# Depthwise convolution with all remaining taps on VectorE, evictions on ScalarE and two buffers of xs; long convolution with four buffers of x

## The chip, the cores and the metric

The kernel is one program on one core of a Trainium2 chip. It is judged by device microseconds of a whole execution. Besides the median of several plain runs there is one execution with the hardware profiler on, from which all rows below come.

## The reference, cut to what matters

The program is a stack of four residual layers on x of 16 x 1024 tokens by 256 channels: windowed attention, an MLP with weights and activations rounded to FP4, a state-space layer, and a ternary MLP. The change lies in the state-space layer alone, in what follows (x and z are the halves of a projection to 1024 channels; 512 channels go through the convolutions):

```
xz = einsum('bld,ed->bel', layernorm(h), W_in);  x, z = split(xz, 2, axis=1)
x = silu(depthwise_conv(pad(x, 3 on the left), conv_w, 4 taps) + conv_b)
y = irfft(rfft(x, 2L) * rfft(k, 2L))[..., :L] + x * D        # long causal convolution, L = 1024
y = y * silu(z);  h = h + einsum('bhl,dh->bld', y, W_out)
```

## The kernel before, in words

Seven phases run one after the other, with a barrier of all engines between them: tables of the state-space kernel, attention, FP4 MLP, `conv_phase`, `long_conv_phase`, gate, ternary MLP. Each engine has its own instruction stream, written out by hand; semaphores order the engines. A step is a turn of the loop of an engine; the engines work on different steps at once.

`conv_phase` takes the 16384 tokens in 32 steps of 512 tokens (`SUPERS`, `SUPER`), each in 4 token tiles (`ST`) and 4 channel tiles of 128 (`CT`). For the tokens of step c: SP loads them (`load`), VectorE makes mean and variance, GpSimd raises the variance to the power -1/2 (`norm`), VectorE normalizes (`normed`), TensorE transposes (`transpose_x`). ScalarE copies the transposed tile rounded to fp32r (`high`), VectorE subtracts to get the rest (`low`). TensorE multiplies each channel tile by the split weights, six matmuls of 512 columns (`project`). ScalarE copies the result to `ci` and writes the last tap with its bias to `ca` (`conv_input`). GpSimd multiplies by the first tap into `ct` and adds that to `ca` (`first_tap`, lines 1530 and 1534). VectorE adds taps 1 and 2 (`tap`, line 1577). ScalarE applies SiLU (`silu`, line 1481), TensorE transposes back (`back`), and VectorE (token tiles 0 and 2) and ScalarE (1 and 3) copy from PSUM to `xo` (`out`, lines 1584 and 1488). After two steps ScalarE's queue stores `xo`, 2 MB, to `xs` (`store`, line 1494); there is one `xo`, so the first copies of the next pair wait until that store has landed. In step a, TensorE runs `back` of a - 1 and `project` of a + 1 by halves, and then the transposes of a + 2.

`long_conv_phase` takes the 512 channels in 32 groups of 16. For group i SP loads x (`load_x`, line 1995), the tables B and C, and a block of Toeplitz columns (`load_toeplitz`, line 2004), each into two buffers. ScalarE reorders x by channel into `xc`, of which there are four (`by_channel`, line 2093). TensorE makes the state of each segment (line 2046), VectorE scans the states, TensorE multiplies by the Toeplitz block (`inside`, line 2057) and by C and the scanned states (`across`, line 2069). ScalarE and VectorE copy half of the result each to `yo` (lines 2119 and 2192), and SP stores it to `ys` (line 2025). In SP's order of step i come: the load of x for group i + 2, the loads of B, C and Toeplitz for it (each behind the wait for its buffer), then the store of group i behind the waits for both copies.

Of the kernel before, what the change touches and what calls it, by code (L numbers as in the profile page):

```python
# [1315 lines left out]
def conv_phase(nc, x2, winT, conv_w, conv_b, ident_d, xs):  # L1316


    with semaphores(nc) as new_semaphore, ExitStack() as ctx:
# [43 lines left out]
        s_t0m = sem("first_tap_products")  # L1363
        s_t0 = sem("first_tap_added")
# [3 lines left out]
        s_xo = [sem(f"xs_ready{b}") for b in range(2)]  # L1368
        s_st = sem("stored")
# [7 lines left out]
        def steps(eng, step):  # L1377
            pipeline(eng, SUPERS, 4, 4, step)

# [5 lines left out]
        @block.sync  # L1385
        def _(sp):
            sp.dma_start(ident[:], ident_d).then_inc(s_w, 16)
            sp.dma_start(stage[:], winT.rearrange("(t p) e -> p t e", p=P)[:, :, 0:S4]).then_inc(s_w, 16)
            sp.dma_start(cw[:], conv_w.rearrange("(t p) j -> p t j", p=P)).then_inc(s_w, 16)
            sp.dma_start(cb[:], conv_b.rearrange("(t p) -> p t", p=P), allow_slow_non_contiguous=True).then_inc(s_w, 16)  # L1390

            def load(c, p):
                sp.dma_start(xl[:, p], x_s[bass.ds(c, 1)].rearrange("o p t d -> p (o t) d")).then_inc(s_xl[p], 16)
            load(0, 0)
            load(1, 1)
            for c in (2, 3):
                sp.wait_ge(s_xn, c - 1)
                load(c, c % 2)

            def step(a, p, turn):  # L1400
                if exists(a + 4):
                    sp.wait_ge(s_xn, a + 3)
                    load(a + 4, p)
            steps(sp, step)

        @block.tensor
        def _(pe):
# [25 lines left out]
            def back(i, token_tiles):  # L1433

                pe.wait_ge(s_sx, i * CT + CT)
                for t in token_tiles:
                    if not (before(i, 1) and t < 2):
                        pe.wait_ge(s_xo[t % 2], i * (ST // 2) + t // 2)
# [20 lines left out]
        def _(act):  # L1459
# [16 lines left out]
            def silu(i, p):  # L1476
# [7 lines left out]
            def out(i, p, turn, t):  # L1484
                act.wait_ge(s_bt, i * ST + t + 1)
                if t == 1 and p == 0:
                    act.wait_ge(s_st, turn * 16)
                nc.scalar.copy(xo[:, :, p, t, :],
                               ps[:, 6 + t % 2, :].rearrange("p (g c) -> p g c", c=GH)).then_inc(s_xo[1], 1)

            def store(turn):
                for b in range(2):
                    act.wait_ge(s_xo[b], turn * ST + ST)
                act.dma_start(o_s[bass.ds(turn, 1)].rearrange("o p g n -> p (o g) n"),
                              xo[:].rearrange("p g b t c -> p g (b t c)")).then_inc(s_st, 16)
# [6 lines left out]
            def step(a, p, turn):  # L1502
# [10 lines left out]
            steps(act, step)  # L1513
            for t in (1, 3):
                out(SUPERS - 1, 1, SUPERS // 2 - 1, t)
            store(SUPERS // 2 - 1)
            act.wait_ge(s_st, 16 * (SUPERS // 2))

        @block.gpsimd
        def _(pool):  # L1520
# [3 lines left out]
            def first_tap(c, p, turn):  # L1524

                for m in range(CT):
                    pool.wait_ge(s_ci, c * CT + m + 1)
                    if m == 0 and p == 1:
                        pool.wait_ge(s_hd, turn + 1)
                    nc.gpsimd.tensor_tensor(ct[:, m, :], ci[:, p, m, 0:SUPER],  # L1530
                                            cw[:, m, 0:1].to_broadcast([P, SUPER]), ALU.mult).then_inc(s_t0m, 1)
                for m in range(CT):
                    pool.wait_ge(s_t0m, c * CT + m + 1)
                    nc.gpsimd.tensor_tensor(ca[:, p, m, :], ca[:, p, m, :], ct[:, m, :], ALU.add).then_inc(s_t0, 1)
                pool.wait_ge(s_t0, c * CT + CT)

            for c in range(3):
                norm(c)
            first_tap(0, 0, 0)

            def step(a, p, turn):
                if exists(a + 1):
                    first_tap(a + 1, 1 - p, turn + p)
                if exists(a + 3):
                    norm(a + 3)
# [3 lines left out]
        def _(dve):  # L1549
# [21 lines left out]

            def tap(i, p, a, m):
# [7 lines left out]
            def out(i, p, turn, t):  # L1580
                dve.wait_ge(s_bt, i * ST + t + 1)
                if t == 0 and p == 0:
                    dve.wait_ge(s_st, turn * 16)
                nc.vector.tensor_copy(xo[:, :, p, t, :],
                                      ps[:, 6 + t % 2, :].rearrange("p (g c) -> p g c", c=GH)).then_inc(s_xo[0], 1)
# [10 lines left out]
            def step(a, p, turn):  # L1596
# [6 lines left out]
                for b in (1, 2):  # L1603
                    if exists(a - 1):
                        out(a - 1, 1 - p, turn - 1 + p, 2 * (b - 1))
                    for m in range(CT):
                        tap(a, p, b, m)
# [5 lines left out]
            for t in (0, 2):  # L1613
                out(SUPERS - 1, 1, SUPERS // 2 - 1, t)
# [309 lines left out]
def long_conv_phase(nc, xs, ident_d, mode_mask_d, prm_d, kpad, btab, ctab, ys):  # L1924
# [3 lines left out]
    with semaphores(nc) as new_semaphore, ExitStack() as ctx:  # L1928
# [14 lines left out]
        xg = sb("xg", [P, 2, SEGS, GH])  # L1943
# [13 lines left out]
        s_x = [sem(f"x_loaded{b}") for b in range(2)]  # L1957
# [19 lines left out]
        def steps(eng, step):  # L1977

            for i in range(XB):
                step(i, i, i // 2)  # L1980
            with eng.Fori(0, G // XB - 2) as j:
                for n in range(XB):
                    step(j * XB + (XB + n), n, j * (XB // 2) + (XB + n) // 2)
            for i in range(G - XB, G):
                step(i, i % XB, i // 2)
# [4 lines left out]
        def _(sp):  # L1990
# [3 lines left out]
            def load_x(i, p):  # L1994
                sp.dma_start(xg[:, p], xs[bass.ds(i, 1)].rearrange("o p s c -> p (o s) c")).then_inc(s_x[p], 16)
# [10 lines left out]
            for i in range(2):  # L2006
# [3 lines left out]
                load_toeplitz(i, i)  # L2010

            def step(i, n, turn):
# [15 lines left out]
            for b in range(2):  # L2028
                sp.wait_ge(s_st[b], 16 * (G // 2))

        @block.tensor
        def _(pe):
# [43 lines left out]
            def step(i, n, turn):  # L2076
# [7 lines left out]
        def _(act):  # L2084
            def by_channel(c, n, turn):

                p = n % 2
                act.wait_ge(s_x[p], turn * 16 + 16)
# [3 lines left out]
                for h in range(2):  # L2092
                    nc.scalar.copy(xc[:, n % XB, 8 * h:8 * h + 8], xg[:, p, :, 8 * h:8 * h + 8].rearrange("p s c -> p c s")).then_inc(s_xc, 1)
# [17 lines left out]
            def step(i, n, turn):  # L2111
                p = n % 2
                if exists(i + 2):
                    by_channel(i + 2, n + 2, turn + 1)
# [5 lines left out]
                if exists(i + 2):  # L2120
                    spread_c(i + 2, n, turn + 1)
            steps(act, step)

        @block.gpsimd
        def _(pool):
# [16 lines left out]
            def step(i, n, turn):  # L2142
# [5 lines left out]
        def _(dve):  # L2148
# [37 lines left out]
            def step(i, n, turn):  # L2186
# [643 lines left out]
```

## Time and profile before

| | us |
|---|---|
| three runs, median (lowest to highest) | 5060.72 (5057.64 to 5261.17) |
| the profiled execution | 5052.98 |
| its span | 5051.2 |
| of that, 3050 to 3635: convolution phase | 585 |
| of that, 3635 to 4045: long convolution phase | 410 |

Busy shares over the whole span are TensorE 84%, VectorE 72%, ScalarE 48%, GpSimd 35%; they are means over phases with different limits. The times of a phase's bounds are read from its first and last instructions, to some 5 us.

### The profile page before, as it was taken

The numbers are of one execution on the slowest core, as the hardware profiler recorded it, in microseconds if no ns is written. First come the engines' busy times: TensorE is split into PE (matmuls) and PEld (weight loads), VectorE is DVE, ScalarE is ACT, GpSimd is POOL, SyncE is SP. The second block draws the span as 40 slices with busy tenths as digits, with TensorE's granted clock in tenths as the row PEclk, the third lists the DMA queues.
The fourth block names the chain that finished last, engine by engine and source line by source line (L and its number), as shares of the span: only waits on it lengthen the run. The fifth ranks groups of instructions, "written<-read, shape, count | busy, mean of one in ns | idle before, by whom it ended". The sixth has DMA issues, their size and how long they took to land. (4 is left out here: it accounts for less than half of the span.)

```text
span 5051.2 us, 96259 instructions
## 1 busy us (share of the span) xinstructions
PE 4248.3 (84%) x32171; PEld 3479.5 (69%) x32171; DVE 3611.8 (72%) x7137; ACT 2403.7 (48%) x4093; POOL 1769.2 (35%) x1446
## 2 busy tenths in 40 slices
PE   2699999999999976888888885666567689969998
PEld 0466666666666645888888884455455579958897
DVE  7667776777776758999999987888644466646665
ACT  2366666666666643433434333555445434424432
POOL 0122222222222211222222225666400044538887
PEclk9999999999999987999999997777688989989999
DMA  1111000000000010111111112332488767633222
GB/s 57 54 33 32 28 31 32 30 32 32 32 28 32 30 44 30 44 49 44 44 49 44 50 38 64 96 96 83 125 274 277 257 201 220 215 103 100 94 98 67
DMA packets 464283, 415.11 MB, mean 82 GB/s; under 512 B 21169, under 2 KB 454577, under 8 KB 455857
## 3 DMA queue, kind: packets, MB, share of 16 engines
q1 hardware_dynamic: 398384, 380.15, 23.6%
q10 hardware_dynamic: 65792, 33.56, 2.2%
q8 instruction: 66, 1.08, 0.1%
q14 instruction: 41, 0.33, 0.0%
HBM read 269.19 MB, written 143.39 MB: 82 GB/s over the span
## 5 line engine op out<-in xcount | busy, mean ns | idle before, releaser
L654 DVE TENSOR_REDUCE at_negmax<-at_ps 128x2 f32<-128x512 f32 x1024 | 701.1, 685 | 170.0 <-PE at_ps L436 163.1
L560 ACT ACTIVATE at_probs<-at_ps 128x512 f32<-128x512 f32 x1024 | 613.3, 600 | 412.1 <-PE at_ps L442 403.7
L436 PE MATMUL at_ps<-at_ks,at_qs 64*128 64x256 f32 x2048 | 509.8, 329 | 3.1 <-DVE at_negmax L654 2.4
L442 PE MATMUL at_ps<-at_qs,at_ks 64*128 64x256 f32 x2048 | 508.5, 329 | 1.0 <-ACT at_probs L560 0.9
L2676 POOL TENSOR_TENSOR tm_g_lo<-tm_ge,tm_g_hi 128x512 fp32r<-128x512 f32 x256 | 422.9, 1689 | 73.8 <-DVE tm_g_hi L2720 73.8
L1049 ACT ACTIVATE fp_sg<-fp_ps 128x352 f32<-128x352 f32 x256 | 119.2, 466 | 615.0 <-PE fp_ps L964 615.0
L436 PEld LDWEIGHTS at_ps<-at_ks,at_qs 64*128 64x128 f32 x2048 | 301.0, 184 | 155.4 <-issue 36.6
L590 POOL TENSOR_TENSOR at_vaug<-at_vf,at_bv_row 128x512 f32<-128x512 f32 x64 | 82.2, 1284 | 860.6 <-PE at_ps L476 860.6
L1095 POOL TENSOR_TENSOR fp_xq<-fp_s,fp_nsc 128x512 f32<-128x512 f32 x64 | 68.1, 1064 | 783.0 <-DVE fp_s L1246 783.0
L308 PE MATMUL at_ps<-at_qk_hi,at_select 128*128 128x256 f32 x1024 | 317.4, 332 | 3.7 <-ACT at_ks L545 1.6
L2653 ACT ACTIVATE tm_ge<-tm_ps,tm_b1c 128x512 f32<-128x512 f32 x256 | 176.5, 689 | 293.3 <-PE tm_ps L2612 293.3
L476 PE MATMUL at_ps<-at_probs,at_vaug 128*32 128x256 f32 x4096 | 314.8, 390 | 0.7 <-ACT at_probs L560 0.7
L442 PEld LDWEIGHTS at_ps<-at_qs,at_ks 64*128 64x128 f32 x2048 | 300.7, 185 | 5.2 <-ACT at_probs L560 3.1
L964 PE MATMUL fp_ps<-fp_gu_hi,fp_xT_hi 128*128 128x352 f32 x1024 | 279.6, 357 | 6.9 <-DVE fp_hx L1256 5.5
L308 PEld LDWEIGHTS at_ps<-at_qk_hi,at_select 128*128 128x128 f32 x1024 | 191.5, 187 | 124.6 <-issue 77.5
L1577 DVE SCALAR_TENSOR_TENSOR cv_ca<-cv_ci,cv_cw,cv_ca 128x512 f32<-128x512 f32 x256 | 272.8, 1126 | 0.0
L2625 PE MATMUL tm_ps<-tm_w_t,tm_g_hi 128*128 128x256 f32 x1024 | 255.1, 290 | 18.1 <-DVE tm_y L2732 18.1
L964 PE MATMUL fp_ps<-fp_gu_hi,fp_xT_lo 128*128 128x352 f32 x1024 | 270.0, 348 | 0.0
L964 PE MATMUL fp_ps<-fp_gu_lo,fp_xT_hi 128*128 128x352 f32 x1024 | 266.5, 344 | 0.0
L309 PE MATMUL at_ps<-at_qk_lo,at_select 128*128 128x256 f32 x1024 | 262.4, 278 | 0.0
L2625 PE MATMUL tm_ps<-tm_w_t,tm_g_lo 128*128 128x256 f32 x1024 | 249.8, 284 | 0.0
L974 PE MATMUL fp_ps<-fp_ident,fp_hq 128*128 128x128 f32 x768 | 119.2, 297 | 134.8 <-DVE fp_hT_lo L1261 134.8
(326 smaller groups left out, 12039.7 us busy)
## 6 DMA issues: line engine op xcount, KB each, us to landing
xs<-cv_xo ACTq DMA_DIRECT2D x16, 2048.0 KB, 8.7
lc_xg<-xs SPq DMA_DIRECT2D x32, 1024.0 KB, 6.7
lc_toep<-kpad SPq DMA_DIRECT2D x32, 1024.0 KB, 6.1
ys<-lc_yo SPq DMA_DIRECT2D x32, 1024.0 KB, 4.7
gt_yl<-ys SPq DMA_DIRECT2D x128, 256.0 KB, 4.6
at_xl<-in_L_attn_x_dram SPq DMA_DIRECT2D x64, 256.0 KB, 2.7
at_xr<-in_L_attn_x_dram SPq DMA_DIRECT2D x64, 256.0 KB, 2.9
x<-at_y SPq DMA_DIRECT2D x64, 256.0 KB, 2.2
```

What stands on the lines that cost most here:

```text
L308: mm(out, select[:, 8 * n + u % 4, :], qk_hi[:, n, u // 4, :], start=True, stop=False)
L309: last = mm(out, select[:, 8 * n + 4 + u % 4, :], qk_lo[:, n, u // 4, :], start=False, stop=True)
L436: return mm(ps[:, h % 2, q * CHUNK:q * CHUNK + CHUNK], qs[rows, p, h // 2, q * P:q * P + P], ks[rows, p, h // 2, :], start=True, stop=True)
L442: return mm(ps[:, 2 + n % 2, t * CHUNK:t * CHUNK + CHUNK], ks[rows, p, h // 2, t * P:t * P + P], qs[rows, p, h // 2, :], start=True, stop= ...
L476: last = mm(ps[32 * j:32 * j + VCOLS, 4 + g // 2, (g % 2) * CHUNK:(g % 2) * CHUNK + CHUNK], vaug[:, p, t, h, :], probs[:, (h ^ 1) % RING, ...
L560: nc.scalar.activation(probs[:, s % RING].rearrange("p t n -> p (t n)"), ps[:, 2 + s % 2, :], ACT.Exp).then_inc(s_exp, 1)
L654: v.tensor_reduce(negmax[:, h, :], ps[:, h % 2, :].rearrange("p (q k) -> p q k", q=QT), AX.X, ALU.max, negate=True).then_inc(s_max, 1)
L964: last = mm(ps[:, 2 * f + n, 0:FH], l[:, p, k, t * P:t * P + P], r[:, k, n, f * FH:f * FH + FH], start=(a == 0 and k == 0), stop=(a == 2 a ...
L1577: nc.vector.scalar_tensor_tensor(ca[:, p, m, :], ci[:, p, m, a:a + SUPER], cw[:, m, a:a + 1], ca[:, p, m, :], ALU.mult, ALU.add).then_inc( ...
L2625: last = mm(ps[:, 6 + t // 2, (t % 2) * DIM:(t % 2) * DIM + DIM], l[:, k, t * P:t * P + P], w2[:, k, :], start=(k == 0 and a == 0 and t % ...
L2653: nc.scalar.activation(ge[:, p, m, :], ps[:, 2 + m % 4, :], ACT.Gelu, bias=b1c[:, m:m + 1]).then_inc(s_ge, 1)
L2676: nc.gpsimd.tensor_tensor(g_lo[:, m, :], ge[:, p, m, :], g_hi[:, m, :].bitcast(F32), ALU.subtract).then_inc(s_lo, 1)
```

## The change

In `conv_phase` GpSimd's first tap goes: its eight instructions per step, the tile `ct` and their semaphores. VectorE runs taps 0, 1 and 2 itself, two channel tiles at a time. All four copies to `xo` are ScalarE's. `xo` has two buffers, stored by SP rather than from ScalarE's queue. TensorE runs each half of `project` before the half of `back`; ScalarE takes SiLU in two halves, the second behind `high`. Since a buffer of `xo` comes round after four steps, the loops of SP and ScalarE are unrolled by four (`pair_steps`).

In `long_conv_phase` `xg` has four buffers; SP loads x four groups ahead. The store of `yo` moves from SP to ScalarE's queue, behind the spreading of C.

The diff, cut to its core:

```diff
@@ conv_phase
-        ct = sb("ct", [P, CT, SUPER])
...
-        xo = sb("xo", [P, GROUPS, 2, ST, GH])
+        xo = sb("xo", [P, 2, GROUPS, 2, ST, GH])
...
+        def pair_steps(eng, step):
+
+            for i in range(4):
+                step(i, i % 2, i // 2, i // 2 % 2, i // 4)
+            with eng.Fori(0, (SUPERS - 8) // 4) as j:
+                for n in range(4, 8):
+                    step(j * 4 + n, n % 2, j * 2 + n // 2, n // 2 % 2, j + 1)
...
@@ sync
-            def step(a, p, turn):
+            def store(turn, b):
+                sp.wait_ge(s_xo, turn * (2 * ST) + 2 * ST)
+                sp.dma_start(o_s[bass.ds(turn, 1)].rearrange("o p g n -> p (o g) n"),
+                             xo[:, b].rearrange("p g b t c -> p g (b t c)")).then_inc(s_st[b], 16)
+
+            def step(a, p, turn, b, q):
                 if exists(a + 4):
                     sp.wait_ge(s_xn, a + 3)
                     load(a + 4, p)
-            steps(sp, step)
+                if p == 0 and exists(a - 1):
+                    store(turn - 1, 1 - b)
+            pair_steps(sp, step)
...
@@ tensor
                 for half in ((0, 1), (2, 3)):
+                    if exists(a + 1):
+                        project(a + 1, half)
                     if exists(a - 1):
                         back(a - 1, half)
-                    if exists(a + 1):
-                        project(a + 1, half)
@@ scalar
-                for t, half in ((1, (0, 1)), (3, (2, 3))):
-                    if exists(a - 1):
-                        out(a - 1, 1 - p, turn - 1 + p, t)
-                    if exists(a + 1):
-                        conv_input(a + 1, 1 - p, turn + p, half)
-                silu(a, p)
+            def step(a, p, turn, b, q):
+                last_b, last_q = (b, q) if p else (1 - b, q - 1 + b)
+                if exists(a + 1):
+                    conv_input(a + 1, 1 - p, turn + p, (0, 1))
+                if exists(a - 1):
+                    for t in (0, 1):
+                        out(a - 1, 1 - p, last_b, last_q, t)
+                if exists(a + 1):
+                    conv_input(a + 1, 1 - p, turn + p, (2, 3))
+                silu(a, p, (0, 1))
+                if exists(a - 1):
+                    for t in (2, 3):
+                        out(a - 1, 1 - p, last_b, last_q, t)
                 if exists(a + 2):
                     high(a + 2)
-                if p == 0 and exists(a - 1):
-                    store(turn - 1)
+                silu(a, p, (2, 3))
@@ gpsimd
-                for m in range(CT):
-                    pool.wait_ge(s_t0m, c * CT + m + 1)
-                    nc.gpsimd.tensor_tensor(ca[:, p, m, :], ca[:, p, m, :], ct[:, m, :], ALU.add).then_inc(s_t0, 1)
...
@@ vector
             def tap(i, p, a, m):
-                if a == 1:
-                    dve.wait_ge(s_t0, i * CT + m + 1)
+                if a == 0:
+                    dve.wait_ge(s_ci, i * CT + m + 1)
                 else:
-                    dve.wait_ge(s_cc, i * CT + m + 1)
+                    dve.wait_ge(s_cc, i * (2 * CT) + tap_index(a - 1, m) + 1)
...
-                for b in (1, 2):
-                    if exists(a - 1):
-                        out(a - 1, 1 - p, turn - 1 + p, 2 * (b - 1))
-                    for m in range(CT):
-                        tap(a, p, b, m)
+                for pair in ((0, 1), (2, 3)):
+                    for b in range(TAPS - 1):
+                        for m in pair:
+                            tap(a, p, b, m)
@@ long_conv_phase
-        xg = sb("xg", [P, 2, SEGS, GH])
+        xg = sb("xg", [P, XB, SEGS, GH])
...
@@ sync
+            for i in range(2, XB):
+                load_x(i, i)
+
+            def step(i, n, turn, quarter):
                 p = n % 2
+                if exists(i + XB):
+                    sp.wait_ge(s_xc, i * 2 + 2)
+                    load_x(i + XB, n)
                 if exists(i + 2):
-                    sp.wait_ge(s_xc, i * 2 + 2)
-                    load_x(i + 2, p)
                     sp.wait_ge(s_b32, i + 1)
                     load_b(i + 2, p)
...
-                sp.wait_ge(s_ya, i * 2 + 2)
-                sp.wait_ge(s_yd, i * 2 + 2)
-                sp.dma_start(ys.rearrange("s (g h) t -> g s h t", h=GH)[bass.ds(i, 1)].rearrange("o s h t -> s (o h) t"),
-                             yo[:, p]).then_inc(s_st[p], 16)
...
@@ scalar
                 if exists(i + 2):
                     spread_c(i + 2, n, turn + 1)
+                act.wait_ge(s_ya, i * 2 + 2)
+                act.wait_ge(s_yd, i * 2 + 2)
+                act.dma_start(ys.rearrange("s (g h) t -> g s h t", h=GH)[bass.ds(i, 1)].rearrange("o s h t -> s (o h) t"),
+                              yo[:, p]).then_inc(s_st[p], 16)
             steps(act, step)
```

## Rows read from the trace of the kernel before

**Rows 1.** Two stages: length, busy us of each engine, granted clock, DMA share, GB/s.

```profile
3200.00:3480.00 280.00, 183.25 (x791) 143.61 (x790) 235.80 (x416) 150.30 (x246) 183.26 (x147) 0.76 0.31 95
3660.00:4020.00 360.00, 252.54 (x3256) 202.28 (x3252) 152.90 (x525) 181.44 (x232) 25.17 (x58) 0.91 0.85 277
```

**Rows 2.** One tile's view, `cv_xo`: count, ns of one, first and last start in us.

```profile
L1494 ACTq MOVE xs<-cv_xo x12: 29/29/29, 3160.2 to 3536.7; - x12
```

**Rows 3.** Groups by line in 3200 to 3480: busy us, mean ns, idle before.

```profile
L1577 DVE SCALAR_TENSOR_TENSOR cv_ca<-cv_ci,cv_cw,cv_ca 128x512 f32<-128x512 f32 x131 | 139.3, 1123 | 0.0
```

**Rows 4.** Timeline, taps and GpSimd additions: start, length, instruction.

```profile
3311.88 5.73 DVE L1577 SCALAR_TENSOR_TENSOR cv_ca<-cv_ci,cv_cw,cv_ca 128x512 f32<-128x512 f32 x4
...
3313.68 6.29 POOL L1534 TENSOR_TENSOR cv_ca<-cv_ca,cv_ct 128x512 f32<-128x512 f32 x4
...
3323.31 2.73 DVE L1577 SCALAR_TENSOR_TENSOR cv_ca<-cv_ci,cv_cw,cv_ca 128x512 f32<-128x512 f32 x4
```

**Rows 5.** Chain of waits in 3200 to 3480: total us, times, longest.

```profile
PE cv_ps L1440 <- ACT cv_sx L1481: 71.6, 16, 6.4
ACT cv_xo L1488 <- DMA xs<-cv_xo: 58.8, 9, 6.5
```

**Rows 6.** Chain of waits in 3660 to 4020.

```profile
ACT lc_xc L2093 <- DMA lc_xg<-xs: 177.6, 29, 7.2
```

**Rows 7.** Timeline of one group of the long convolution, SP and ScalarE.

```profile
3814.33 0.33 SPq L1995 DMA_DIRECT2D lc_xg<-xs  x1
...
3821.59 3.74 ACT L2093 COPY lc_xc<-lc_xg 128x1024 f32<-128x1024 f32 x2 [6.59 <-DMA lc_xg<-xs]
...
3826.46 0.36 SPq L2025 DMA_DIRECT2D ys<-lc_yo  x1
```

**Rows 8.** Timeline of VectorE's other work in one step.

```profile
3321.42 1.37 DVE L78 TENSOR_SCALAR cv_xn<-cv_xl,cv_mv,cv_rstd 128x256 f32<-128x256 f32 x4
...
3331.43 1.39 DVE L59 BATCH_NORM_STATS2 cv_stats<-cv_xl 128x6 f32<-128x256 f32 x4
...
3333.28 0.39 DVE L71 TENSOR_SCALAR cv_veps<-cv_mv 128x4 f32<-128x4 f32 x1
3334.13 1.23 DVE L1562 TENSOR_TENSOR cv_xT_lo<-cv_ps,cv_xT_hi 128x1024 fp32r<-128x1024 f32 x1 [0.47 <-ACT cv_xT_hi L1462]
```

**Rows 9.** Stretches between TensorE's bursts, columns as in rows 1.

```profile
3364.80:3367.40 2.60, 0.02 (x1) 0.00 (x0) 2.54 (x10) 2.60 (x6) 2.38 (x3) 1.00 0.14 40
3367.40:3369.70 2.30, 1.09 (x8) 0.85 (x8) 1.61 (x2) 0.82 (x1) 2.30 (x3) 0.86 0.96 291
3369.70:3375.40 5.70, 5.48 (x12) 3.80 (x12) 2.03 (x6) 0.65 (x2) 2.78 (x3) 0.50 0.76 234
3376.50:3380.40 3.90, 3.90 (x23) 3.09 (x21) 3.90 (x5) 3.73 (x8) 3.32 (x3) 1.00 0.21 74
3380.40:3386.70 6.30, 0.01 (x1) 0.00 (x1) 6.30 (x7) 3.10 (x6) 5.95 (x5) 0.68 0.00 0
```

**Rows 10.** Timeline of TensorE, a projection half and the next work.

```profile
3376.50 0.71 PE L1429 MATMUL cv_ps<-cv_xT_hi,cv_w_hi 128*128 128x512 f32 x2
...
3379.38 1.03 PE L1416 MATMUL cv_ps<-cv_ident,cv_xn 128*128 128x128 f32 x8
```

**Rows 11.** Timeline of ScalarE's work in a step.

```profile
3306.93 0.59 ACT L1472 COPY cv_ci<-cv_ps 128x512 f32<-128x512 f32 x1
...
3308.08 0.59 ACT L1472 COPY cv_ci<-cv_ps 128x512 f32<-128x512 f32 x1
...
3331.01 1.15 ACT L1481 ACTIVATE cv_sx<-cv_ca 128x512 f32<-128x512 f32 x2
...
3333.09 1.00 ACT L1462 CAST cv_xT_hi<-cv_ps 128x1024 fp32r<-128x1024 f32 x1
```

**Rows 12.** Two stretches of 2 us, columns as in rows 1.

```profile
3802.00:3804.00 2.00, 2.00 (x28) 1.80 (x19) 1.55 (x5) 0.69 (x2) 0.00 (x0) 1.00 1.01 418
3812.00:3814.00 2.00, 1.34 (x28) 1.35 (x32) 0.00 (x0) 2.00 (x5) 0.00 (x0) 0.69 0.01 3
```

More of the change, by code:

```diff
@@ L1367, in conv_phase @@
         s_bt = sem("back_transposed")
-        s_xo = [sem(f"xs_ready{b}") for b in range(2)]
-        s_st = sem("stored")
+        s_xo = sem("xs_ready")
+        s_st = [sem(f"stored{b}") for b in range(2)]
         x_s = x2.rearrange("(c t p) d -> c p t d", t=ST, p=P)
@@ L1378, in steps @@
             pipeline(eng, SUPERS, 4, 4, step)
+        def pair_steps(eng, step):
[4 more added lines that the diff above has]
+                    step(j * 4 + n, n % 2, j * 2 + n // 2, n // 2 % 2, j + 1)
+            for i in range(SUPERS - 4, SUPERS):
+                step(i, i % 2, i // 2, i // 2 % 2, i // 4)
         def exists(c):
@@ L1403, in step @@
                     load(a + 4, p)
-            steps(sp, step)
+                if p == 0 and exists(a - 1):
+                    store(turn - 1, 1 - b)
+            pair_steps(sp, step)
+            store(SUPERS // 2 - 1, 1)
+            for b in range(2):
+                sp.wait_ge(s_st[b], 16 * (SUPERS // 4))
         @block.tensor
@@ L1474, in conv_input, with silu @@
                                          scale=cw[:, m, TAPS - 1:TAPS]).then_inc(s_ci, 1)
-            def silu(i, p):
-                for m in range(CT):
+            def silu(i, p, channel_tiles):
+                for m in channel_tiles:
                     act.wait_ge(s_ca, i * CT + m + 1)
@@ L1482, in silu, with out @@
                                          ca[:, p, m, :].rearrange("p (t n) -> p t n", t=ST), ACT.Silu).then_inc(s_sx, 1)
-            def out(i, p, turn, t):
+            def out(i, p, b, q, t):
                 act.wait_ge(s_bt, i * ST + t + 1)
[L1486 to L1495, printed above, removed]
+                if t == 0 and p == 0:
+                    act.wait_ge(s_st[b], q * 16)
+                nc.scalar.copy(xo[:, b, :, p, t, :],
+                               ps[:, 6 + t % 2, :].rearrange("p (g c) -> p g c", c=GH)).then_inc(s_xo, 1)
             act.wait_ge(s_wc, 2)
@@ L1500, in _ @@
             high(1)
-            def step(a, p, turn):
-                for t, half in ((1, (0, 1)), (3, (2, 3))):
-                    if exists(a - 1):
-                        out(a - 1, 1 - p, turn - 1 + p, t)
-                    if exists(a + 1):
-                        conv_input(a + 1, 1 - p, turn + p, half)
-                silu(a, p)
+            def step(a, p, turn, b, q):
[11 more added lines that the diff above has]
+                        out(a - 1, 1 - p, last_b, last_q, t)
                 if exists(a + 2):
                     high(a + 2)
-                if p == 0 and exists(a - 1):
-                    store(turn - 1)
[L1513 to L1517, printed above, removed]
+                silu(a, p, (2, 3))
+            pair_steps(act, step)
+            for t in range(ST):
+                out(SUPERS - 1, 1, 1, SUPERS // 4 - 1, t)
         @block.gpsimd
@@ L1570, in head, with tap_index @@
                 dve.wait_ge(s_hd, turn + 1)
+            def tap_index(a, m):
+                return m // 2 * 4 + a * 2 + m % 2
             def tap(i, p, a, m):
-                if a == 1:
-                    dve.wait_ge(s_t0, i * CT + m + 1)
+                if a == 0:
+                    dve.wait_ge(s_ci, i * CT + m + 1)
                 else:
-                    dve.wait_ge(s_cc, i * CT + m + 1)
+                    dve.wait_ge(s_cc, i * (2 * CT) + tap_index(a - 1, m) + 1)
                 nc.vector.scalar_tensor_tensor(ca[:, p, m, :], ci[:, p, m, a:a + SUPER], cw[:, m, a:a + 1], ca[:, p, m, :],
                                                ALU.mult, ALU.add).then_inc(s_cc if a < TAPS - 2 else s_ca, 1)
[L1580 to L1585, printed above, removed]
             for c in range(3):
@@ L1612, in _ @@
             steps(dve, step)
-            for t in (0, 2):
-                out(SUPERS - 1, 1, SUPERS // 2 - 1, t)
 MODES = 8
@@ L1956, in long_conv_phase @@
         s_w = sem("constants_loaded")
-        s_x = [sem(f"x_loaded{b}") for b in range(2)]
+        s_x = [sem(f"x_loaded{b}") for b in range(XB)]
         s_b = [sem(f"b_loaded{b}") for b in range(2)]
@@ L1979, in steps @@
             for i in range(XB):
-                step(i, i, i // 2)
+                step(i, i, i // 2, 0)
             with eng.Fori(0, G // XB - 2) as j:
                 for n in range(XB):
-                    step(j * XB + (XB + n), n, j * (XB // 2) + (XB + n) // 2)
+                    step(j * XB + (XB + n), n, j * (XB // 2) + (XB + n) // 2, j + 1)
             for i in range(G - XB, G):
-                step(i, i % XB, i // 2)
+                step(i, i % XB, i // 2, G // XB - 1)
         block = ctx.enter_context(nc.Block())
@@ L2074, in _, with step @@
             segment_states(1, 1)
-            def step(i, n, turn):
+            def step(i, n, turn, quarter):
                 inside(i, n, turn)
@@ L2092, in by_channel @@
                 for h in range(2):
-                    nc.scalar.copy(xc[:, n % XB, 8 * h:8 * h + 8], xg[:, p, :, 8 * h:8 * h + 8].rearrange("p s c -> p c s")).then_inc(s_xc, 1)
+                    nc.scalar.copy(xc[:, n % XB, 8 * h:8 * h + 8], xg[:, n % XB, :, 8 * h:8 * h + 8].rearrange("p s c -> p c s")).then_inc(s_xc, 1)
             def spread_c(c, n, turn):
@@ L2109, in _, with step @@
             spread_c(1, 1, 0)
-            def step(i, n, turn):
+            def step(i, n, turn, quarter):
                 p = n % 2
                 if exists(i + 2):
-                    by_channel(i + 2, n + 2, turn + 1)
+                    by_channel(i + 2, n + 2, quarter + (n + 2) // XB)
                 act.wait_ge(s_y, i + 1)
@@ L2121, in step @@
                     spread_c(i + 2, n, turn + 1)
+                act.wait_ge(s_ya, i * 2 + 2)
+                act.wait_ge(s_yd, i * 2 + 2)
+                act.dma_start(ys.rearrange("s (g h) t -> g s h t", h=GH)[bass.ds(i, 1)].rearrange("o s h t -> s (o h) t"),
+                              yo[:, p]).then_inc(s_st[p], 16)
             steps(act, step)
+            for b in range(2):
+                act.wait_ge(s_st[b], 16 * (G // 2))
         @block.gpsimd
@@ L2140, in _, with step @@
             spread_b(1, 1, 0)
-            def step(i, n, turn):
+            def step(i, n, turn, quarter):
                 if exists(i + 2):
@@ L2184, in _, with step @@
             scan(1, 1)
-            def step(i, n, turn):
+            def step(i, n, turn, quarter):
                 p = n % 2
```

26 lines of the change are left out of this document (4 added, 22 removed).

## The prediction

> **What bounds the kernel now.** The diff touches two of the seven phases, so I first cut the span into stages and read those two [rows 1]. In the convolution phase VectorE is busy 236 of 280 us (84%), no other engine over 66%; in the long convolution no engine passes 71%, but the DMA engines stand at 0.85. Neither stage is full, so what matters is which wait ends last.
>
> Convolution. Its period is read in the view of the tile `cv_xo`: the loop's register move beside the store on ScalarE's queue, and with it the store of a pair of steps, comes every (3536.7 - 3160.2) / 11 = 34.23 us, so a step takes 17.11 us [rows 2]. Two things hold it there. First, a VectorE tap costs 1.12 us on average [rows 3], although four taps take 2.73 us (0.683 each) while GpSimd is idle; beside the GpSimd additions on the same tile four take 5.73 (1.43 each) [rows 4]. So some 0.44 us of each tap is owed to the first tap, which runs on GpSimd beside it. Second, the chain of waits shows ScalarE held for 58.8 us in 9 waits by the store of `xo` (6.5 us of each pair, because there is one `xo`), and TensorE held for 71.6 us in 16 waits by SiLU output, which comes only when the slowed taps are done [rows 5].
>
> Long convolution. ScalarE waits for the load of `xg` once in each group, 29 times in 360 us, so a group takes 12.41 us; the waits are 177.6 us, 6.1 each [rows 1, 6]. The timeline closes the loop: SP issues the load at 3814.33, it lands before 3821.59, the reordering copies take 3.74 us, the copies of `yo` follow, SP issues the store at 3826.46 and, being in program order, only then the next load [rows 7]. A load whose data sit two groups ahead is thus issued behind a store that waits for the current group; in between the DMA engines run dry (a share of 0.15 of the stage).
>
> **The change, part by part.** *Taps.* Eight GpSimd instructions per step go, four taps on VectorE come (12 instead of 8), and its two copies to `xo` go to ScalarE. What stays on VectorE per step: statistics to variance 2.24 us (3331.43 to 3333.67), the low part 1.23, the normalization 1.37 [rows 8], a head copy every second step (0.1), some 0.15 of semaphores: 5.1 us. The price of a tap lies between 0.683 and 1.43 us [rows 4]; I take 0.683, since the row with GpSimd idle is the condition that the change makes lasting: GpSimd keeps one small power instruction per step. So VectorE needs 12 x 0.683 + 5.1 = 13.3 us. The second tap of a tile now waits for the first with one other tap between them, not three; a tap is longer than any semaphore delay seen here, so I cost that at nothing (if the cover failed, 12 x 0.1 us).
>
> *Order on TensorE and ScalarE.* `project` now runs ahead of `back`, and SiLU comes in two halves, the second behind `high`. I walk one step from the start of `low` (time 0). It ends at 1.23, TensorE starts 0.24 later (1.5). What a projection half costs depends on the granted clock: 12 matmuls are busy 5.48 us at 0.50 (the 1.2 GHz level) and take 2.88 us to the next work at 1.00 (3376.50 to 3379.38) [rows 9, 10]. The clock stayed at 1.00 over an idle stretch of 2.60 us, and fell within the one of 6.30 us (0.68 on average there); after a fall the next 5.7 us stood at 0.50 [rows 9]. In the new step TensorE would end its transposes about 13.1 us after 0 and start again at 15.3 + 1.5, an idle stretch of 3.7 us, between the two. Rows therefore bound the clock from both sides; I take the fall, since work today falls to 0.50 also behind 2.60 us idle, 1.09 us busy and a further gap within the 2.30 us row [rows 9].
>
> With the fall: first half until 7.0, `back` of two tiles 1.25 (8.2), second half at the full level 2.75 (10.95). ScalarE then takes the last convolution input, 1.15 (from 3306.93 to 3308.08 one input copy with its scaled one), two SiLUs 1.15, two copies to `xo` 1.1 (the copies of this shape take 0.59), and `high` 1.0 [rows 11], with overlaps of 0.1 between instructions: 15.25 us, when the next `low` can begin. That is over VectorE's 13.3, so the period is 15.25. Its other half of SiLU, 1.15 us, lies behind `high` and is needed only after the next first projection half, 5.5 us later: covered; at the full level the cover is 2.75 us, still enough. Without the fall the walk is 2.9 us shorter, 12.3, and VectorE's 13.3 decides. The convolution therefore gives (17.11 - 15.25) x 31 = 58 us, at most (17.11 - 13.3) x 31 = 118 us.
>
> *Two buffers of `xo`, store on SP.* The 6.5 us wait per pair is in the 17.11 already and can't be added. A store now has a whole pair (30.5 us) to land; today, with the next pair's copies waiting for it, it is in 6.5 us after that wait begins [rows 5]. On SP the store waits for the last copy of the pair; queued behind it is the load of x for a step that starts its statistics over 15 us later. I cost it at nothing; if it delayed that load it would show on VectorE as a wait for DMA every second step, up to those 6.5 us.
>
> *Four buffers of x, store on ScalarE's queue.* Load x goes four groups ahead, waiting only for a copy done two groups before. The Toeplitz load still waits for the group's products, and x, B and C of the following groups are issued right behind it. The loop above is gone. Next late are: ScalarE's own 6.3 us per group (181.4 / 29), TensorE's 8.7 (252.5 / 29), and the DMA engines' 0.85 x 12.41 = 10.55 us [rows 1]. So I forecast a period of 10.55: (12.41 - 10.55) x 30 = 56 us. What ScalarE now waits for ahead of its store, VectorE's copies of the same group, start with the same TensorE release as its own copies, and its spreading of C comes between; queued behind are the reordering copies of the group after next, and ScalarE has 10.55 - 6.3 = 4 us per group to spare for them.
>
> Moving a store to another issuing engine might be thought to add transfer rate; a window without a store beside the load moves nothing (3812 to 3814: share 0.01) and one with both reaches 418 GB/s [rows 12], so here it is order that costs. The Trainium skill (DMA: Bandwidth & Descriptors, Issuing engines are not separate DMA queues) says that DMAs of all issuing engines run on the same 16 DMA engines and only sequencer time is saved. By it the moved store alone would be worth nothing, and a gain must come from the released order; the rows say what that order costs.
>
> **Sum.** 58 + 56 = 114 us off. Against the profiled execution (5052.98 us, span 5051.2) that is 4939; its time lies 7.7 us under the median of the three runs, so against the median 5060.72 it is 4947.
>
> **Rivals.** *The clock holds.* TensorE stays at 1.00 over an idle of 3.7 us; VectorE's 13.3 us decides: 118 + 56 = 174 off, 4887 us. For it: the 2.60 us row; against: the 6.30 us row, and the phases that fall today.
>
> *The long convolution goes below the DMA's present busy time.* Requests queued deeper would move bytes faster: a group carries 277 GB/s x 12.41 us = 3.44 MB, in 8.2 us at the 418 GB/s of the best window, and TensorE's 8.7 us would then decide: 58 + (12.41 - 8.7) x 30 = 169 off, 4892 us. Against: while the DMA engines are busy the stage moves 277 / 0.85 = 326 GB/s, and 418 is one window of 2 us. The Trainium skill (HBM Reference, Specifications (TRN2)) gives about 425 GB/s for a core that streams alone; by it a group would need about 8.1 us, an estimate. No stretch of this stage holds such a rate for a group.
>
> *Only one stage gains.* If transfers of x merely stretch those of the Toeplitz block, whose loop remains, the long convolution keeps 12.41: 58 off, 5003 us; a convolution held by a new wait while the long one gains gives 5005. For it: the share is already 0.85.
>
> *Slower.* A tap's price isn't GpSimd's doing but that of two SBUF inputs under load, so all twelve cost the contended 1.43: 12 x 1.43 + 5.1 = 22.3 us a step, (22.3 - 17.11) x 31 = 161 us more, less 56: 5166 us. The convolution turns slower above a mean tap of (17.11 - 5.1) / 12 = 1.0 us, the program above 1.15. Against it stand the four taps of 2.73 us, issued while ScalarE and TensorE were working.
>
> **How the numbers follow.** Forecast 0.46, clock holds 0.24, faster long convolution 0.10, one stage only 0.16, slower 0.04. The prediction is the first, 4947 us. Its own spread is some 25 us, from half a microsecond a step in both stages. The range takes in the clock case, the 4892 of the third and the one-stage cases: 4870 to 5010, leaving out the slower case and the joint best (both stages at their floors, 4832). Two per cent is 101 us, about what a measurement of this kernel can tell from no change: below 4959.5 counts as faster. The first case is below it in about two of three, the second and third always: 0.66 faster, 0.30 within 2%, 0.04 slower.
>
> **What would show it.** Right: taps near 0.68 to 0.77 us with no spread; no ScalarE wait for the store of `xo`; a pair of convolution steps near 30.5 us with VectorE waiting about 2 us per step for `high`; granted clock about 0.7 there; the long convolution near 10.5 us per group, ScalarE's waits for `xg` gone, DMA share near 1. A step of 13.3 us with VectorE never idle is the clock rival. Taps above 1 us, or `xg` still waited for, would make the prediction wrong.

## The result and the profile after

The changed kernel takes 0.9662 of the time of the kernel before (95% interval 0.9609 to 0.9715): 4882.20 and 4894.25 us beside 5057.64 and 5060.72, some 171 us off. In the profiled execution of the changed kernel (5090.19 us) the ternary MLP, which the change doesn't touch, took about 196 us longer than in the profile of before, as in two of the profiles below; so phases are compared, not spans, and executions that much longer are left out of the times of whole runs.

From a phase's first load to the next one's, the convolution took 585.2 us (3049.8 to 3635.0) and takes 482.0 (3060.0 to 3542.0); the long convolution took 410.2 (to 4045.2) and takes 344.2 (to 3886.2). That is 103 and 66 us, 169 together. The same convolution code took 479.8 to 482.6 us in five profiles (this one and four of the experiments), the same long convolution code 344.2 to 353.2 in seven (10.18 to 10.55 us a group). So a difference of 3 us means little in the first and of 9 us in the second, and 66 is the most that the second gained, 57 the least.

A stretch of each phase in the changed kernel, with the columns of [rows 1]:

```profile
3200.00:3450.00 250.00, 179.18 (x858) 146.86 (x856) 219.81 (x489) 179.56 (x306) 18.13 (x18) 0.87 0.37 113
3600.00:3800.00 200.00, 154.56 (x2221) 123.93 (x2222) 102.22 (x354) 127.27 (x158) 17.31 (x40) 0.97 1.01 331
```

VectorE is busy 88% of the convolution (84% before), GpSimd 7% (65%), the granted clock is 0.87 (0.76); in the long convolution the DMA engines are full (a share of 1.01), at 331 GB/s. The tile `cv_xo`, which answers to [rows 2]:

```profile
L1505 ACT COPY cv_xo<-cv_ps x128: 566/590/614, 3104.5 to 3530.8; 128x512 f32<-128x512 f32 x128
...
L1409 SPq MOVE xs<-cv_xo x12: 29/29/29, 3151.5 to 3463.7; - x12
```

A pair of steps now comes every (3463.7 - 3151.5) / 11 = 28.38 us, a step takes 14.19. The taps, from the view of `cv_ca` (ns: least, median, most), beside [rows 3, 4]:

```profile
L1579 DVE SCALAR_TENSOR_TENSOR cv_ca<-cv_ci,cv_cw,cv_ca x384: 736/745/754, 3086.7 to 3522.8; 128x512 f32<-128x512 f32 x192
```

The spread is gone: 736 to 754 ns where the mean was 1123 (lengths of single taps; neighbours overlap, so twelve take less than twelve times that). The chain of waits in 3110 to 3470, against [rows 5]:

```profile
PE cv_ps L1446 <- DVE cv_xT_lo L1560: 95.4, 24, 4.0
DVE cv_xT_lo L1560 <- ACT cv_xT_hi L1479: 37.8, 26, 2.9
```

No engine waits for a store of `xo` any more. Gone too is a wait that is not among [rows 5], from the same view of the kernel before in 3200 to 3480:

```profile
DVE cv_xn L78 <- POOL cv_rstd L1523: 28.7, 9, 3.2
```

There VectorE's normalization waited 3.2 us in every second step for GpSimd's power instruction, which stood behind the additions in GpSimd's order.

What closes the step is a round: VectorE waits 37.8 / 26 = 1.5 us per step for `high`, and TensorE 4 us for the `low` that follows. One step of it in the timeline:

```profile
3294.60 1.23 DVE L1560 TENSOR_TENSOR cv_xT_lo<-cv_ps,cv_xT_hi 128x1024 fp32r<-128x1024 f32 x1 [1.60 <-ACT cv_xT_hi L1479]
...
3296.07 0.89 PE L1446 MATMUL cv_ps<-cv_xT_hi,cv_w_hi 128*128 128x512 f32 x2 [3.98 <-DVE cv_xT_lo L1560]
...
3297.03 8.03 DVE L1579 SCALAR_TENSOR_TENSOR cv_ca<-cv_ci,cv_cw,cv_ca 128x512 f32<-128x512 f32 x12
...
3300.52 1.04 PE L1457 MATMUL cv_ps<-cv_ident,cv_sx 128*128 128x128 f32 x8
...
3306.83 0.17 DVE L71 TENSOR_SCALAR cv_veps<-cv_mv 128x4 f32<-128x4 f32 x1
...
3307.55 1.04 ACT L1479 CAST cv_xT_hi<-cv_ps 128x1024 fp32r<-128x1024 f32 x1
...
3308.63 1.22 DVE L1560 TENSOR_TENSOR cv_xT_lo<-cv_ps,cv_xT_hi 128x1024 fp32r<-128x1024 f32 x1 [1.04 <-ACT cv_xT_hi L1479]
```

Twelve taps take 8.03 us (0.669 each). TensorE's first projection half runs from 3296.07 to 3300.52, 4.45 us. VectorE has done its statistics at 3307.0 and, but for a copy of 0.17 us, stands until `high`, at 3307.55 to 3308.59, lets `low` begin at 3308.63, 14.03 us after the one before. The granted clock through the next step, against [rows 9]:

```profile
3306.13:3310.10 3.97, 0.00 (x1) 0.01 (x1) 2.44 (x11) 3.52 (x7) 1.01 (x1) 1.00 0.00 0
3310.10:3313.20 3.10, 3.10 (x7) 2.45 (x8) 3.10 (x8) 0.08 (x1) 0.00 (x0) 0.51 0.16 44
3313.40:3320.10 6.70, 6.70 (x42) 5.61 (x40) 6.70 (x13) 6.15 (x11) 0.00 (x0) 0.99 0.14 50
```

After 4 us without work the clock reads 0.51 over the first 3.1 us of the projection, and is full again behind that. The stretch without work itself reads 1.00, so such a row doesn't tell the level at which work starts again.

The steps are not all alike. TensorE in another one:

```profile
3346.74 1.04 PE L1433 MATMUL cv_ps<-cv_ident,cv_xn 128*128 128x128 f32 x8
3351.75 1.22 PE L1446 MATMUL cv_ps<-cv_xT_hi,cv_w_hi 128*128 128x512 f32 x2 [3.98 <-DVE cv_xT_lo L1560]
...
3357.03 1.48 PE L1457 MATMUL cv_ps<-cv_ident,cv_sx 128*128 128x128 f32 x8
3358.27 0.72 PE L1446 MATMUL cv_ps<-cv_xT_hi,cv_w_hi 128*128 128x512 f32 x2
...
3367.05 0.74 PE L1446 MATMUL cv_ps<-cv_xT_hi,cv_w_hi 128*128 128x512 f32 x2 [3.98 <-DVE cv_xT_lo L1560]
```

Here the whole half runs at 0.50 and takes 5.28 us, and the step takes 15.30. Of the 26 steps between 3111 and 3480 us four, every seventh, are like this; the other 22 take 13.7 to 14.1 us, with a half of 4.2 to 4.5.

In the long convolution the stores, from the view of `lc_yo`, and ScalarE's longest kind of wait in 3600 to 3830, against [rows 6, 7]:

```profile
L2112 ACTq MOVE ys<-lc_yo x24: 29/29/29, 3611.5 to 3845.7; - x24
...
DMA to landing us min/median/max: 4.4/8.7/10.2
```

```profile
ACT lc_yo L2107 <- PE lc_ps L2058: 68.5, 22, 4.5
```

A group takes (3845.7 - 3611.5) / 23 = 10.18 us. ScalarE's waits for `xg`, which headed the list, are not in it any more; it waits for results of TensorE.

### The profile page after: what moved, and what is told of

Its sections match the earlier page's. It is cut to its first block and busy times, and to the rows that moved or that the text cites. A ratio compares the mean times of both kernels' runs of the same rounds, so it can differ in the third digit from the quotient of the medians.

```text
span 5088.4 us, 96138 instructions
## 1 busy us (share of the span) xinstructions
PE 4268.9 (84%) x32171; PEld 3513.1 (69%) x32171; DVE 3748.1 (74%) x7201; ACT 2432.5 (48%) x4157; POOL 1407.0 (28%) x1190
## 3 DMA queue, kind: packets, MB, share of 16 engines
q8 instruction: 65, 1.06, 0.1%
## 5 line engine op out<-in xcount | busy, mean ns | idle before, releaser
L2670 POOL TENSOR_TENSOR tm_g_lo<-tm_ge,tm_g_hi 128x512 fp32r<-128x512 f32 x256 | 390.3, 1559 | 245.5 <-DVE tm_g_hi L2714 245.5
L2619 PE MATMUL tm_ps<-tm_w_t,tm_g_hi 128*128 128x256 f32 x1024 | 308.5, 330 | 152.2 <-DVE tm_y L2726 152.2
L2714 DVE CAST tm_g_hi<-tm_ge 128x512 fp32r<-128x512 f32 x256 | 292.4, 1213 | 176.4 <-PE tm_ps L2619 176.4
L2619 PEld LDWEIGHTS tm_ps<-tm_w_t,tm_g_hi 128*128 128x128 f32 x1024 | 241.3, 236 | 159.4 <-DVE tm_y L2726 100.3
L2619 PE MATMUL tm_ps<-tm_w_t,tm_g_lo 128*128 128x256 f32 x1024 | 301.0, 324 | 0.0
```

What stands on the lines that cost most here:

```text
L2619: last = mm(ps[:, 6 + t // 2, (t % 2) * DIM:(t % 2) * DIM + DIM], l[:, k, t * P:t * P + P], w2[:, k, :], start=(k == 0 and a == 0 and t % ...
L2670: nc.gpsimd.tensor_tensor(g_lo[:, m, :], ge[:, p, m, :], g_hi[:, m, :].bitcast(F32), ALU.subtract).then_inc(s_lo, 1)
L2714: v.tensor_copy(g_hi[:, m, :], ge[:, p, m, :]).then_inc(s_hi, 1)
```

## Experiments

The theory after the result: the convolution gained by taps that no longer run beside GpSimd, and is now held by the round `low`, `project` at a fallen clock, ScalarE, `high`, `low`; the long convolution gained by loads that no longer wait behind a store, and is now held by bytes. The rivals: the buffer of `xo` or the new orders made the gain; VectorE or TensorE, not the clock or the bytes, is what holds. Phase lengths are from the profile of each kernel, first load to first load.

**Each phase alone.** `conv_phase` new with `long_conv_phase` old, and the other way round.

> The convolution phase as changed, the long convolution as before. If the two gains are separate, as the sum in the prediction takes them: a convolution step stays at 14.0 us and the long convolution at 12.4 us a group, some 103 us off the time before (about 4955). If the gain of the long convolution feeds on the new convolution, the two parts do not add up to the 171 us of the whole.

> The long convolution as changed, the convolution phase as before. Separate gains: 17.1 us a step, 10.0 us a group with the DMA engines at a share near 1, some 66 us off (about 4993). If the order of the loads were not what held the group, it stays at 12.4 us and the time is unchanged.

The first took 0.9785 (0.9757 to 0.9814) of the time before, with phases of 482.2 and 409.5 us; the second 0.9882 (0.9853 to 0.9910), with 585.3 and 350.4. The gains are separate: 103 us for the first phase, 60 for the second.

**One buffer of `xo`.**

```diff
-        xo = sb("xo", [P, 2, GROUPS, 2, ST, GH])
+        xo = sb("xo", [P, GROUPS, 2, ST, GH])
...
                 if t == 0 and p == 0:
-                    act.wait_ge(s_st[b], q * 16)
+                    act.wait_ge(s_st, turn * 16)
...
```

> The changed kernel with a single buffer of xo, everything else as changed. If the second buffer is what took away the 6.5 us of ScalarE's wait per pair, that wait comes back: a pair goes from 28.0 to some 34 us. If the wait would have shrunk anyhow because the copies to xo come later behind the store, ScalarE waits 1 to 2 us a pair and a pair stays under 30 us.

The wait for the store in 3150 to 3450, and the loop's move beside the store:

```profile
ACT cv_xo L1504 <- DMA xs<-cv_xo: 13.9, 11, 2.1
```

```profile
L1409 SPq MOVE xs<-cv_xo x12: 29/29/29, 3143.5 to 3468.8; - x12
```

The wait is back, but as 1.3 us a pair, the second of the two cases expected; a pair takes 29.57 us, the phase 506.7. So in the changed kernel the second buffer is worth some 25 us, not the 16 x 6.5 = 104 that the old wait would suggest.

**First tap back on GpSimd** (all else as changed; VectorE runs taps 1 and 2).

```diff
@@ gpsimd
+            def first_tap(c, p, turn):
...
+                if exists(a + 1):
+                    first_tap(a + 1, 1 - p, turn + p)
@@ vector
...
-                    for b in range(TAPS - 1):
+                    for b in range(1, TAPS - 1):
```

> The changed kernel with the first tap back on GpSimd, so 8 taps on VectorE and 8 GpSimd instructions a step. If GpSimd beside it is what slows a tap, the mean tap goes from 0.74 back to about 1.1 us, VectorE needs 8 x 1.1 + 5.1 = 13.9 us and SiLU comes later: a step of 14.0 to 15.5 us. If GpSimd is innocent, taps stay at 0.74 us, VectorE needs 11.0 us, and the step stays at 14.0 us or below.

Groups by line in 3200 to 3450, the store's move, and VectorE's and GpSimd's work around a normalization:

```profile
L1598 DVE SCALAR_TENSOR_TENSOR cv_ca<-cv_ci,cv_cw,cv_ca 128x512 f32<-128x512 f32 x121 | 118.0, 1044 | 0.0
...
L1551 POOL TENSOR_TENSOR cv_ca<-cv_ca,cv_ct 128x512 f32<-128x512 f32 x60 | 84.0, 1432 | 0.0
```

```profile
L1412 SPq MOVE xs<-cv_xo x12: 29/29/29, 3158.0 to 3520.9; - x12
```

```profile
3308.15 4.95 POOL L1551 TENSOR_TENSOR cv_ca<-cv_ca,cv_ct 128x512 f32<-128x512 f32 x4
...
3313.26 1.02 POOL L1540 TENSOR_TENSOR cv_rstd<-cv_veps,cv_neg_half 128x4 f32<-128x4 f32 x1 [0.16 <-POOL cv_ca L1551]
...
3314.31 1.38 DVE L78 TENSOR_SCALAR cv_xn<-cv_xl,cv_mv,cv_rstd 128x256 f32<-128x256 f32 x4 [3.06 <-POOL cv_rstd L1540]
...
3315.61 10.53 DVE L1598 SCALAR_TENSOR_TENSOR cv_ca<-cv_ci,cv_cw,cv_ca 128x512 f32<-128x512 f32 x8
```

The mean tap is back up at 1044 ns, with fewer taps on VectorE; of the 256 taps of the phase the 69 with no GpSimd tap work beside them take 737 to 748 ns. So GpSimd's part in a tap's price is shown. The step takes 16.50 us, a us more than the top of what was expected, and the phase 558.8: 77 of the 103 us are gone. These 77 are not the taps' price alone. In every second step the normalization again waits, here 3.06 us, for the power instruction behind GpSimd's additions, as it did in the kernel before; how the 77 us divide between the two is not shown.

**Old orders on TensorE and ScalarE**, taps and buffers kept.

```diff
@@ tensor
-                    if exists(a + 1):
-                        project(a + 1, half)
                     if exists(a - 1):
                         back(a - 1, half)
+                    if exists(a + 1):
+                        project(a + 1, half)
@@ scalar
...
-                silu(a, p, (0, 1))
...
+                silu(a, p, range(CT))
                 if exists(a + 2):
                     high(a + 2)
-                silu(a, p, (2, 3))
```

> The changed kernel with the orders of before on TensorE (back ahead of project) and ScalarE (SiLU whole, ahead of high), taps on VectorE and two buffers of xo kept. If the new orders carry part of the gain, high comes 1 to 1.5 us later and a convolution step goes from 14.0 to some 15.4 us (about 40 us slower than the changed kernel). If the taps and the buffer carry it all, the step stays at 14.0 us or falls toward VectorE's 13 us.

```profile
L1409 SPq MOVE xs<-cv_xo x12: 29/29/29, 3149.5 to 3466.1; - x12
```

A step takes 14.39 us in this view, 0.2 more, and the phase 485.3 us: the orders are worth about 3 us, which one profile hardly tells from nothing. The 40 us of the first case did not come. (The whole took 4902 to 4912 us, more above the changed kernel's 4882 and 4894 than this phase explains; in its profile the long convolution took 351.4 us and the attention 1733.5, both within what the same code takes in the other profiles, 344.2 to 353.2 and 1719 to 1734.) Undone singly, first tap, buffer and orders lose 77 + 25 + 3 = 105 us, close to the 103 of the phase. That is no proof that the list is complete: losses of parts undone singly need not add up, and the copies to `xo` on ScalarE and the store on SP were never undone.

**Filling TensorE's idle stretch.** Matmuls whose result the next projection overwrites, behind the transposes; 14 or 4 of them.

```diff
+            def fill(c):
+                pe.wait_ge(s_ci, c * CT + 1)
+                for _ in range(14):
+                    mm(ps[:, 2, :], w_hi[:, 0, 0:P], w_hi[:, 0, :], start=True, stop=True)
...
                 if exists(a + 2):
                     transpose_x(a + 2)
+                if exists(a + 1):
+                    fill(a + 1)
```

> The changed kernel with 14 matmuls of 512 columns added to TensorE behind the transposes of each convolution step; their result is overwritten by the next projection. They fill the idle stretch of 4.2 us. If the fall of the granted clock in that stretch holds the step at 14.0 us, the clock stays at 1.00, the first projection half takes 2.8 instead of 4.2 us, and VectorE decides: 12.5 to 13.3 us a step, 22 to 45 us off the changed kernel. If the clock is not what holds it, or the added work only delays the next projection, the step stays at 14.0 us or grows.

> The changed kernel with 4 instead of 14 added matmuls behind the transposes, so TensorE still stands idle for some 3 us. If it is the granted clock through which the added matmuls work, and 3 us of idleness still make it fall, the first projection half runs at 0.50 again and the step stays at 14.0 us. If the clock holds over 3 us, the step is 12.8 us as with 14. If the added matmuls worked in some other way, a step in between is expected.

With 14, a stretch of the phase, the store's move, and TensorE in one step:

```profile
3200.00:3450.00 250.00, 228.63 (x1217) 188.04 (x1216) 242.49 (x540) 196.27 (x336) 19.16 (x19) 1.00 0.39 118
```

```profile
L1409 SPq MOVE xs<-cv_xo x12: 29/29/29, 3142.3 to 3424.3; - x12
```

```profile
3306.52 3.43 PE L1463 MATMUL cv_ps<-cv_w_hi 128*128 128x512 f32 x14
3311.58 0.73 PE L1446 MATMUL cv_ps<-cv_xT_hi,cv_w_hi 128*128 128x512 f32 x2 [1.63 <-DVE cv_xT_lo L1567]
...
3314.48 1.03 PE L1457 MATMUL cv_ps<-cv_ident,cv_sx 128*128 128x128 f32 x8
```

The clock stays at 1.00, the half takes 2.90 us, VectorE is busy 97%, a step takes 12.82 us and the phase 440.0, 42 us less than in the changed kernel. The whole takes 0.9590 (0.9559 to 0.9621) of the time before, 4850 to 4857 us. It is clearly faster than the kernel before. Against the changed kernel the intervals of the two ratios just touch; there the phase tells the difference. With 4, the stretch, the store's move and TensorE's timeline:

```profile
3200.00:3450.00 250.00, 196.38 (x923) 158.91 (x922) 221.18 (x492) 177.97 (x303) 18.14 (x18) 0.86 0.38 113
```

```profile
L1409 SPq MOVE xs<-cv_xo x12: 29/29/29, 3149.8 to 3457.5; - x12
```

```profile
3301.78 1.17 PE L1463 MATMUL cv_ps<-cv_w_hi 128*128 128x512 f32 x4
3306.00 1.22 PE L1446 MATMUL cv_ps<-cv_xT_hi,cv_w_hi 128*128 128x512 f32 x2 [3.06 <-DVE cv_xT_lo L1567]
...
3310.35 1.04 PE L1457 MATMUL cv_ps<-cv_ident,cv_sx 128*128 128x128 f32 x8
```

The last added matmul ends at 3302.95; 3.06 us later two matmuls take 1.22 us again, and the half lasts until 3310.35, 4.35 us. The clock stays at 0.86. A step takes 13.99 us and the phase 476.9, 5 less than without and 3 less than the least of the five profiles. So added work alone does little; holding the clock does it.

**Which part frees the long convolution.** Four buffers of x with the store on SP as before; two buffers with the store on ScalarE's queue.

```diff
@@ first: sync, behind the loads of step i
+                sp.wait_ge(s_ya, i * 2 + 2)
+                sp.wait_ge(s_yd, i * 2 + 2)
+                sp.dma_start(ys.rearrange("s (g h) t -> g s h t", h=GH)[bass.ds(i, 1)].rearrange("o s h t -> s (o h) t"),
+                             yo[:, p]).then_inc(s_st[p], 16)
... (and taken out of ScalarE's step)
@@ second
-        xg = sb("xg", [P, XB, SEGS, GH])
+        xg = sb("xg", [P, 2, SEGS, GH])
...
-                if exists(i + XB):
+                if exists(i + 2):
                     sp.wait_ge(s_xc, i * 2 + 2)
-                    load_x(i + XB, n)
-                if exists(i + 2):
+                    load_x(i + 2, p)
...
```

> The changed kernel with the store of yo back on SP behind the loads, four buffers of x kept. If the loop broke because x is loaded four groups ahead, a group stays at 10.0 to 10.5 us. If moving the store off SP's order is what broke it, a group returns to about 12.4 us.

> The changed kernel with two buffers of x as before, the store of yo on ScalarE's queue kept. If the order of SP alone held the load back, a group stays at 10.0 to 10.5 us. If depth of buffers is needed, x again lands late: ScalarE waits for it and a group takes 11.5 to 12.4 us.

The store's move in the first; in the second that, and ScalarE's wait for x and the stretch in 3600 to 3800:

```profile
L2020 SPq MOVE ys<-lc_yo x24: 29/29/29, 3610.7 to 3848.4; - x24
```

```profile
L2110 ACTq MOVE ys<-lc_yo x24: 29/29/29, 3600.9 to 3852.8; - x24
```

```profile
ACT lc_xc L2079 <- DMA lc_xg<-xs: 72.6, 18, 7.1
```

```profile
3600.00:3800.00 200.00, 157.15 (x2080) 126.74 (x2080) 95.85 (x324) 117.47 (x150) 16.09 (x36) 0.89 0.91 312
```

A group takes 10.33 us in the first and 10.95 in the second, the phases 346.2 and 368.2 us. Either edit alone breaks the old loop. Four buffers alone can't be told from both edits together (344.2 to 353.2 us); the moved store alone gives 42 us, with x landing late by 4.0 us a group, between the two cases expected.

**Half of the Toeplitz bytes.** From the third group on only the channels of the first half are loaded; the others are multiplied by an older block, so the output is another.

```diff
-            def load_toeplitz(i, p):
-                sp.dma_start(toep[:, p], bass.AP(tensor=kpad.tensor, offset=1 + i * (GH * 2 * P),
-                                                 ap=[[1, P], [2 * P, GH], [1, P]])).then_inc(s_t[p], 16)
+            def load_toeplitz(i, p, heads=GH // 2):
+                sp.dma_start(toep[:, p, 0:heads], bass.AP(tensor=kpad.tensor, offset=1 + i * (GH * 2 * P),
+                                                          ap=[[1, P], [2 * P, heads], [1, P]])).then_inc(s_t[p], 16)
...
-                load_toeplitz(i, i)
+                load_toeplitz(i, i, GH)
```

> The changed kernel with only the first half of each Toeplitz block loaded from the third group on (the other channels are multiplied by an older block, so the output is another). If the bytes through the DMA engines now hold a group of the long convolution, 0.52 of 3.44 MB less brings it from 10.0 to 8.5 or, held by TensorE, 8.7 to 9 us. If TensorE or a wait holds it, it stays near 10 us.

```profile
3600.00:3800.00 200.00, 171.80 (x2350) 137.73 (x2350) 111.14 (x377) 134.93 (x169) 18.63 (x42) 0.92 0.86 301
```

```profile
L2112 ACTq MOVE ys<-lc_yo x24: 29/29/29, 3597.9 to 3820.1; - x24
```

A group takes 9.66 us and the phase 322.8, 21 to 30 us less than in the seven profiles; the DMA engines' share falls to 0.86. Neither case came in full: 15% fewer bytes take 5 to 8% off a group, not the 10 to 15% of the first. Bytes hold the group of the changed kernel, but only for 0.5 to 0.9 us; below that something else does. TensorE is busy 0.86 of the stretch, 8.3 us of a group, so it alone isn't shown to be that, and what is stays open.

## Why the prediction was right, and where its sizes were off

Direction and range held: 4947 us with 4870 to 5010 was forecast, and 4882 and 4894 were measured. The gain was 171 us where 114 were forecast. The forecast's own spread of some 25 us would not have held the result; the range did, since it took in the clock rival.

*Taps.* Right: 0.67 us each, no spread, and the experiment with GpSimd shows the cause. The 0.44 us owed to GpSimd compares a tap's length with a spacing; like with like, 139.3 / 131 = 1.06 against 0.683 [rows 3, 4], it is 0.38, and no sum used it. VectorE's 13.3 us was a little high: with the clock held it runs the step in 12.82. That the first tap also held up the normalization, 3.2 us a pair, was not seen; since the walk builds the new step from its parts, the sum did not need it.

*The round through `high`, the first term off.* Its mechanism held: idle stretch, fallen clock, VectorE waiting 1.5 us (forecast about 2). Its size did not: the walk charged the whole first projection half at 0.50, 5.5 us, from a row of a stretch that stayed low for 5.7 us. One step in seven is that walk almost exactly: a half of 5.28 us, a `back` of 1.24 (forecast 1.25), 15.30 us in all (forecast 15.25). In the others the clock rises within the half. In the step shown first the half took 4.45 us, 1.05 less than charged, and `back` behind it 0.80, 0.45 less; the second half and ScalarE's chain took 0.26 more, which gives 14.0 us, as measured. The granted clock was forecast near 0.7 and was 0.87. In phase time this term is 103 us instead of 58; some 12 of the difference lie outside the count of 31 full steps (2.92 x 31 = 91).

*The clock rival* gave 4887 us, nearly the time measured, by a mechanism that did not occur: the clock fell in all 26 steps between 3111 and 3480 us. That the time came near this rival's is luck, not support for it. What it describes is the kernel with 14 added matmuls, whose step of 12.82 us is below its 13.3.

*Orders, store, buffers.* No wait of VectorE for a load behind the store on SP appeared, so costing it at nothing was right. The prediction did not price the second buffer of `xo`, since its wait was inside the 17.11 us; it is worth 25 us. The new orders, which the walk took as given, hardly matter.

*Long convolution.* The forecast of 10.55 us per group came out at 10.18, the DMA share at 1.0; the same code took 10.38 to 10.55 in six other profiles, so the busy share of 0.85 was the right thing to multiply. The 331 GB/s of the stretch, instead of the 326 assumed, make 0.16 us of the 0.37 that were left. The rival of 8.7 us fell: 418 GB/s was one window, the 200 us shown above move 331. On the moved store, the Trainium skill (DMA: Bandwidth & Descriptors, Issuing engines are not separate DMA queues) sees only sequencer time to save; here that edit alone gave 42 us. Somewhat more than half of it is order: the DMA share rose from 0.85 to 0.91. The rest came as rate while busy, 326 to 343 GB/s (312 / 0.91), and why is not shown; no single store got quicker, for one takes 7.9 us to land there and took 4.7 before.

## What to carry to other kernels

Price an operation from rows with and without its neighbour engine busy; moving the neighbour's work onto the engine that looks full can shorten both. Look in each engine's program order for small work that others need, or a load that needs nothing, standing behind something that waits or runs long. When an engine with a clock that falls stands idle once per step, walk the step with the part of the work that meets the low clock, read from several steps since it varies, and try harmless work in the gap.

## What was not expected of the hardware

Fourteen discarded matmuls per step, 3.43 us of TensorE, made the phase 42 us shorter; four, leaving 3.06 us idle, 5. After about 4 us of idleness the clock was low for about 3 us in the step shown first, and for the whole half of 5.28 us in every seventh step; the kernel before shows 5.7 us at 0.50 [rows 9]. What sets that length is open. With the first tap on GpSimd its own additions take 1432 ns in the mean: over the whole phase the 77 with no tap beside them take 1256 to 1342 ns, the 36 with a tap beside them for over half their time 1687 in the mean. So both engines pay for working side by side.
